# New issue orders for the attention steps of a cross-attention and ternary feed-forward kernel

**Trace summary.** The page is one execution under the profiler, slowest core; times in us unless marked ns, Lnnn a source line. Parts: engine busy times, 40 slices in busy tenths (PEclk is TensorE's granted clock), DMA queues, the critical chain, the costliest instruction groups (busy, mean ns, idle before and its releaser), DMA issues.

```text
span 1398.1 us, 31749 instructions
## 1 busy us (share of the span) xinstructions
PE 1217.5 (87%) x10460; PEld 851.4 (61%) x10460; DVE 1100.3 (79%) x2105; ACT 954.6 (68%) x2254; POOL 754.4 (54%) x531
## 2 busy tenths in 40 slices
PE   4367899999999999999999999999886759999997
PEld 2245676777777767767776777777665525445453
DVE  5756798888888988898888889888964348888885
ACT  1238877677677767777776777677777627777775
POOL 3475567677667767676776667677652011222221
PEclk9688999999999999999999999999987679999999
DMA  6214411111111111111111111111122111111110
GB/s 218 74 61 145 141 33 27 38 26 25 25 31 25 31 35 28 25 25 31 25 31 26 37 26 25 27 29 31 30 90 82 57 36 46 62 45 60 45 60 30
DMA packets 77579, 67.99 MB, mean 49 GB/s; under 512 B 49120, under 2 KB 57312, under 8 KB 77536
## 3 DMA queue, kind: packets, MB, share of 16 engines
q1 hardware_dynamic: 73024, 49.08, 12.8%
q10 hardware_dynamic: 4512, 18.36, 4.1%
HBM read 51.16 MB, written 16.25 MB: 48 GB/s over the span
## 4 chain that ended last, share of the span: by engine, by line
PE 48%; DVE 27%; issue 10%; ACT 10%; DMA 2%; POOL 2%; ACTq 1%; DVEq 0%; SPq 0%; POOLq 0%
PE PJ L560 29%; PE PT L669 7%; PE CTX L682 3%; PE Z L659 3%; DVE Kb L1298 3%; DVE WS L1532 3%; DVE nmax L1327 2%; ACT Zsq L1134 2%; DVE Qb L1279 2%; DVE Qb L1269 1%; DMA XC<-x_scratch 1%; ACT Pb L993 1%; DVE qvar L1273 1%; PE PJ L620 1%; PE PJ L600 1%
## 5 line engine op out<-in xcount | busy, mean ns | idle before, releaser
L438 POOL TENSOR_TENSOR kr<-kvar,half 128x16 f32<-128x16 f32 (+1 forms) x96 | 294.7, 3080 | 123.4 <-DVE kvar L1293 123.3
L993 ACT ACTIVATE Pb<-Z,nmax 100x345 f32<-100x345 f32 x512 | 276.4, 550 | 20.6 <-DVE SD L1322 14.5
L1005 ACT ACTIVATE PTs<-PT 128x400 f32<-128x400 f32 (+1 forms) x384 | 192.5, 501 | 87.7 <-PE PT L669 78.6
L669 PE MATMUL PT<-ident,Pb 100*128 100x100 f32 (+1 forms) x1536 | 211.7, 262 | 32.7 <-ACT PTs L1005 32.6
L1327 DVE TENSOR_REDUCE nmax<-Z 100x2 f32<-100x690 f32 x256 | 222.3, 869 | 16.4 <-PE Z L659 16.4
L669 PEld LDWEIGHTS PT<-ident,Pb 100*128 100x128 f32 (+1 forms) x1536 | 166.0, 151 | 81.8 <-ACT PTs L1005 38.0
L438 POOL TENSOR_TENSOR fs<-fs,half 128x1 f32<-128x1 f32 x75 | 41.3, 551 | 195.0 <-DVE fs L1507 111.7
L834 PE MATMUL Z<-W,XQT 128*128 128x512 fp8e4 (+1 forms) x600 | 129.7, 367 | 7.8 <-DVE WS L1532 6.2
L1286 DVE TENSOR_TENSOR Kb<-PJ,Bk 128x512 f32<-128x512 f32 (+1 forms) x96 | 65.9, 687 | 74.6 <-PE PJ L560 74.6
L438 POOL TENSOR_TENSOR qr<-qvar,half 100x16 f32<-100x16 f32 x32 | 94.7, 2960 | 48.9 <-DVE qvar L1275 48.9
L993 ACT ACTIVATION_READ_ACCUMULATOR Pb<-Z,nmax 100x1 f32 x512 | 105.2, 206 | 0.0
(11 more groups left out here) (212 smaller groups left out, 3180.9 us busy)
## 6 DMA issues: line engine op xcount, KB each, us to landing
Yf<-yT SPq DMA_DIRECT2D x32, 361.0 KB, 3.3
Xb<-x SPq DMA_DIRECT2D x32, 200.0 KB
x_scratch<-X SPq DMA_DIRECT2D x32, 200.0 KB
XC<-x_scratch SPq DMA_DIRECT2D x25, 256.0 KB, 2.7
out<-OUT SPq DMA_DIRECT2D x25, 256.0 KB, 2.0
RW<-w1r ACTq DMA_DIRECT2D x8, 704.0 KB, 4.4
RW<-w2r ACTq DMA_DIRECT2D x8, 704.0 KB, 4.1
RW<-w3r ACTq DMA_DIRECT2D x8, 704.0 KB, 4.2
```

The source lines that it names most:

```text
L438: pool.tensor_tensor(dst, src, half[0:rows, 0:n], ALU.pow).then_inc(ready, 1)
L669: mm = pe.transpose(PT[0:ROWS[c], j * S1:j * S1 + S1], Pb[0:S1, g % 2, j, c * P:c * P + ROWS[c]], ident[0:S1, 0:S1])
L993: act.activation(Pb[0:S1, g % 2, j, :], S[j][0:S1, 0:MAIN], ACT.Exp, bias=nmax[:, h:h + 1], accum_out=rsum[b[1] % 2][:, h:h + 1]).then_inc ...
L1005: act.activation(PTs[CH * (g % 2) + c][0:ROWS[c], :], PT[0:ROWS[c], 0:GROUP * S1], ACT.Copy).then_inc(pt_copied, 1)
```

**Starting point.**

| | before |
|---|---|
| time, median of 3 runs | 1400.22 us (1398.73 to 1405.31) |
| the profiled execution | 1400.06 us, span 1398.1 us |
| TensorE matmul busy | 1217.5 us (87%) |
| VectorE busy | 1100.3 us (79%) |
| ScalarE busy | 954.6 us (68%) |
| GpSimd busy | 754.4 us (54%) |
| from 300 to 1000 us: TensorE, VectorE busy in each 100 us | 93.3 to 94.9, 83.8 to 88.7 |
| granted TensorE clock, 300 to 1000 us | 0.97 to 1.00 |

**Computes.**

```python
def _L0_xattn_ref(x, y, Wq, bq, Wk, bk, Wv, bv, Wkv_dca, bkv_dca, ...):
    kv_dca = (y[:, -16:, :] @ Wkv_dca + bkv_dca).reshape(b, 16, 2, H, HD)
    k_dca = _ln(kv_dca[:, :, 0], kn_dca_w, kn_dca_b)
    q = _ln((x @ Wq + bq).reshape(b, s1, H, HD), qn_w, qn_b)
    kv = concatenate([y_main @ Wk + bk, y_main @ Wv + bv], -1).reshape(b, s2, H, 2 * HD)
    k, v = _ln(kv[..., :HD], kn_w, kn_b), kv[..., HD:]
    ctx = _attn(qT, kT, vT) + _attn(qT, k_dcaT, v_dcaT)      # two softmaxes, added
    return ctx @ Wo + bo
x = x + _L0_xattn_ref(_layernorm(x), ctx_1024, ...)          # x: (32, 100, 512), ctx: (32, 361, 256), 16 heads of 32
x = x + _L0_ffn_ref(_layernorm(x), w1, w2, w3)               # ternary weights, 8-bit activations, hidden 1408
```

**Modification.** The orders of all four engines in a step are rewritten. On ScalarE the second half of a batch entry's softmax moves into the next body, with the copies that follow it. The reciprocal row sums are still spread by a copy on VectorE. VectorE's casts (`high_...`) and scalings (`norm_...`) are placed beside GpSimd's powers. Five steps in place of three are unrolled in front of the loop, and the scale of the ternary weights is worked out at entry 3 in place of entry 1.

The diff is cut: the `freed(...)` lists are left out (marked), and in TensorE's, ScalarE's and VectorE's parts the line `if live(...):` in front of a call is not shown.

```diff
@@ -274,11 +274,11 @@
 
         def steps(eng, body):
 
-            for k in range(3):
+            for k in range(5):
                 body((0, k))
-            with eng.Fori(0, (BATCH - 6) // 2) as i:
-                body((i, 3))
-                body((i, 4))
+            with eng.Fori(0, (BATCH - 8) // 2) as i:
+                body((i, 5))
+                body((i, 6))
             for k in range(BATCH - 3, BATCH + 2):
                 body((0, k))
 
@@ -298,7 +298,7 @@
 
 
         SUMS = {0: range(0, 6), 1: range(6, 12)}
-        WEIGHED = (0, 1)
+        WEIGHED = (0, 3)
         TERNARY = {BATCH - 3: range(0, 4), BATCH - 2: range(4, 8), BATCH - 1: range(8, 12)}
 
         def rounded_in_front(b, g):
@@ -486,25 +486,26 @@
 
             def body(b):
                 prev2, prev, next1, next2, next3 = (shift(b, k) for k in (-2, -1, 1, 2, 3))
+                if live(prev):
+                    low_ctx(prev)
                 if live(next1):
                     low_q(next1)
-                    low_k(next1, 1)
-                if live(prev):
-                    low_ctx(prev)
                 if live(next2):
-                    k_norm(next2, 0)
+                    k_norm(next2, 1)
                 if live(next1):
                     low_k(next1, 2)
                 if live(next2):
-                    k_norm(next2, 1)
+                    low_k(next2, 0)
                     k_norm(next2, 2)
-                    low_k(next2, 0)
                 if live(next1):
                     residual(next1)
+                if live(next3):
+                    low_y(next3)
                 if live(next2):
                     q_norm(next2)
+                    low_k(next2, 1)
                 if live(next3):
-                    low_y(next3)
+                    k_norm(next3, 0)
                     x_norm(next3)
 
             for k in (-3, -2, -1):
@@ -715,83 +716,86 @@
                 A, B = (PJ[b[1] % 2], PJ[1 - b[1] % 2])
                     turn_p(prev, 2, 0)
+                    context(prev, 1)
...
+                    turn_k(next1, 0, A)
+                    turn_p(prev, 2, 1)
...
-                    project_k(next1, 2, A)
-                    turn_p(prev, 2, 1)
+                    project_k(next1, 2, B)
...
-                    project_o(prev2, B)
...
+                    project_o(prev2, A)
+                    turn_p(prev, 2, 2)
                     scores(b, 0)
-                    turn_p(prev, 2, 2)
...
-                    turn_k(next1, 0, A)
-                    context(prev, 1)
+                    turn_k(next1, 1, B)
                     turn_p(prev, 3, 0)
...
-                    project_q(next1, B)
...
+                    project_q(next1, A)
                     turn_p(prev, 3, 1)
...
+                    turn_d(prev, B)
                     context(prev, 2)
+                    scores(b, 1)
                     turn_p(prev, 3, 2)
...
-                    turn_k(next1, 1, A)
...
-                    turn_k(next1, 2, B)
+                    turn_k(next1, 2, A)
...
+                    turn_r(prev, B)
+                    context(prev, 3)
                     turn_p(b, 0, 0)
-                    scores(b, 1)
...
-                    turn_d(prev, A)
+                    context_d(prev)
...
+                    project_k(next2, 0, A)
                     turn_p(b, 0, 1)
-                    context(prev, 3)
-                    context_d(prev)
...
+                    project_v(next1, 0, B)
+                    scores(b, 2)
...
+                    turn_q(next1, A)
                     turn_p(b, 0, 2)
...
-                    project_v(next1, 0, B)
-                    scores(b, 2)
...
-                    turn_q(next1, A)
...
+                    project_v(next1, 1, B)
                     turn_p(b, 1, 0)
...
-                    turn_r(prev, B)
-                    context(b, 0)
...
-                    project_v(next1, 1, A)
...
+                    project_k(next2, 1, A)
                     turn_p(b, 1, 1)
...
-                    project_k(next2, 0, B)
...
-                    project_v(next1, 2, A)
+                    project_v(next1, 2, B)
                     scores(b, 3)
                     turn_p(b, 1, 2)
...
-                    turn_x(next2, B)
...
-                    project_k(next2, 1, A)
...
+                    turn_x(next2, A)
+                    context(b, 0)
 
             pe.wait_ge(dkt_high, DT)
             pe.wait_ge(bv_ready, 1)
@@ -1029,82 +1033,80 @@
             def body(b):
                 prev2, prev, next1, next2, next3 = (shift(b, k) for k in (-2, -1, 1, 2, 3))
                 A, B = (PJ[b[1] % 2], PJ[1 - b[1] % 2])
+                    square_k(next1, 0)
+                    copy_pt(prev, 0, 1)
+                    copy_v(b, 0, A)
+                    affine_q(b, B)
+                    copy_pt(prev, 0, 2)
+                    softmax(prev, 8)
+                    copy_v(b, 1, A)
+                    copy_pt(prev, 1, 0)
+                    softmax(prev, 9)
+                    softmax(prev, 10)
+                    softmax(prev, 11)
+                weight_pieces(prev, 2)
+                    copy_pt(prev, 1, 1)
+                    square_k(next1, 1)
+                    copy_pt(prev, 1, 2)
+                    copy_v(b, 2, A)
+                    high_x(next1, B)
+                    copy_pt(prev, 2, 0)
+                    softmax(prev, 12)
+                    affine_k(next1, 0, A)
+                    softmax(prev, 13)
+                    copy_pt(prev, 2, 1)
+                    softmax(prev, 14)
+                    square_k(next1, 2)
+                    softmax(prev, 15)
+                weight_pieces(prev, 3)
+                    copy_pt(prev, 2, 2)
                     softmax_dca(prev)
-                    copy_pt(prev, 2, 1)
-                    square_k(next1, 2)
-                    copy_pt(prev, 2, 2)
-                    affine_k(next1, 0, A)
+                    affine_k(next1, 1, B)
+                    copy_pt(prev, 3, 0)
                     softmax(b, 0)
-                    copy_pt(prev, 3, 0)
                     softmax(b, 1)
                     softmax(b, 2)
                     softmax(b, 3)
                 weight_pieces(b, 0)
                     copy_pt(prev, 3, 1)
+                    copy_d(prev, B)
                     square_q(next1)
                     copy_pt(prev, 3, 2)
-                    affine_k(next1, 1, A)
-                    copy_pt(b, 0, 0)
-                    affine_k(next1, 2, B)
-                    copy_d(prev, A)
-                    copy_pt(b, 0, 1)
+                    affine_k(next1, 2, A)
                     softmax(b, 4)
                     softmax(b, 5)
+                    copy_ctx(prev)
+                    copy_pt(b, 0, 0)
                     softmax(b, 6)
                     softmax(b, 7)
                 weight_pieces(b, 1)
-                    copy_pt(b, 0, 2)
-                    copy_v(next1, 0, B)
-                    copy_ctx(prev)
-                    affine_q(next1, A)
-                    copy_pt(b, 1, 0)
-                    softmax(b, 8)
-                    softmax(b, 9)
-                    copy_v(next1, 1, A)
-                    softmax(b, 10)
-                    softmax(b, 11)
-                weight_pieces(b, 2)
-                    copy_pt(b, 1, 1)
-                    square_k(next2, 0)
-                    copy_v(next1, 2, A)
-                    high_x(next2, B)
-                    copy_pt(b, 1, 2)
-                    softmax(b, 12)
-                    copy_pt(b, 2, 0)
-                    softmax(b, 13)
-                    square_k(next2, 1)
-                    softmax(b, 14)
-                    softmax(b, 15)
-                weight_pieces(b, 3)
 
             act.wait_ge(o_ready, 1)
             for k in (-3, -2, -1):
@@ -1389,80 +1391,82 @@
             def body(b):
                 prev2, prev, next1, next2, next3 = (shift(b, k) for k in (-2, -1, 1, 2, 3))
                 A, B = (PJ[b[1] % 2], PJ[1 - b[1] % 2])
-                    norm_k(next1, 0)
+                    dca_shift(prev)
+                    high_k(next1, 0)
+                    bias_k(next1, 2, B)
+                    norm_k(next1, 1)
+                    var_k(next1, 2)
-                    add_x(prev2, B)
+                    add_x(prev2, A)
                     copy_dca(b, 0)
                 clip_pieces(b, 0)
                     row_max(b, 0, 0)
-                    var_k(next1, 2)
-                    high_k(next1, 0)
                     row_max(b, 0, 1)
-                    norm_k(next1, 1)
-                    bias_q(next1, B)
+                    dca_scale(prev)
+                    bias_q(next1, A)
+                    spread_r(prev)
                     norm_k(next1, 2)
-                    dca_scale(prev)
-                    var_q(next1)
                     row_max(b, 1, 0)
                     copy_dca(b, 1)
-                    high_k(next1, 1)
+                    var_q(next1)
```

(201 more changed lines are left out.)

27 lines of the change are left out of this document (2 added, 25 removed).

**Outcome.** Change in run time: -2.9%.

The kernel after takes 1362.38 us (median of 4 runs, 1360.17 to 1364.42) against 1402.13 us of the kernel before on the same chip (median of 4 runs, 1398.73 to 1405.31). The ratio is 0.9708, with a 95% interval from 0.9682 to 0.9733. The profiled execution took 1362.68 us, with a span of 1360.9 us.

The account below looks back on a forecast made before the run. The prediction took TensorE to set the pace in the attention loop, busy about 94 of every 100 us. Two thirds of 2.1 us, 1.4 us in some 27 steps, gave 38 us, less a few for the ramp: 1366 us, range 1336 to 1404.

Parts of the forecast that it names:

- the place where TensorE stood still: Attention loop: TensorE waits at one place per step, for the normalised queries from VectorE, 1.51 us in a 30.4 us step.
- The size of what could be won: Attention loop: without the wait a step would be 28.3 us in place of 30.4 us, 2.1 us less.
- slow clock: TensorE's matmuls after the query wait: every second step pays about 1.2 us more, 0.6 us in the mean.
- What was won: Attention loop: 1.4 us saved in each of some 27 steps, 38 us together.
- The two thirds: Attention loop: the share of the 2.1 us a step taken as won, 1.4 us.
- More work between the query projection and the turning (transposing) of the queries: TensorE: a projection of keys and one of values come in between, about 10 us where 8.5 stood.
- Where the remaining third goes: Attention loop: the part of the 2.1 us not counted as won; the third key block may come up to 1 us late.
- the third key block: VectorE's key scaling behind the spread copy: may now come up to 1 us late.
- the walk through the new order: New step order followed: the queries are ready about when TensorE asks for them.
- Casts beside GpSimd's powers: VectorE in a step: the change moves casts beside powers; no size of its own given.
- The way to the other side: Attention loop: third key block, then queries, each 1.5 us late with slow clock; step 31.5 us, kernel 1430 us; slower: chance 0.19.
- The front: Ahead of the loop: the longer ramp takes a few us off the 38 us gain.

**Why the prediction was right, and where it was not.**

The prediction was 1366 us, between 1336 and 1404 us; measured were 1362.4 us, 2.9% less than before. The number is right to 4 us, and so is the place where TensorE stood still. The way from there to the number is right only in part, and that it met so closely is partly luck.

**The main cause.** TensorE stands still for less time in each step of the attention loop. Before, it waited 1.5 us a step for the scaled queries, because VectorE's spread of the reciprocal row sums, which stood just ahead of the query scaling, was held to 2.27 us by a GpSimd subtraction (the low part of y) beside it. After, that copy takes 0.43 us, and VectorE has the queries scaled 8.5 us after it starts on their bias, in place of 9.9 us. TensorE no longer waits for them; it waits 1.0 us for the scaling of the small softmax (the one over the 16 added keys), which is now held up itself. When in the old kernel nothing was changed but the start of that one subtraction, moved behind the query scaling, the copy fell to 0.43 us, the wait went, and the kernel took 1348.5 us in place of 1402.8: the whole gain of the change and 14 us more. The reverse, the subtraction put back beside the copy in the new order, was not tried.

**The size of what could be won** was right. The prediction put the step without any wait at 28.3 us, 2.1 us under 30.4 us (1.5 us of wait, 0.6 us of slow clock behind it). Measured without waits: 28.7 us in the old order and 28.1 us in the new one.

**What was won** came out near the forecast, 1.4 us in 27 steps. It is 1.48 us (30.76 to 29.28 us), in three parts: 0.7 us less standing still (1.75 to 1.04 us in the mean of the 27 steps), 0.5 us for the slow clock (in 10 of the 27 steps the matmuls took 1.3 us longer, at a mean granted clock of 0.95; in none after the change), and 0.3 us because the matmuls in the new order take 28.2 us in place of 28.5 us. The last part was not foreseen. The two thirds that the prediction counted of the 2.1 us were a discount, not worked out from the new order. And the prediction saw that the subtraction holds the spread copy up, but not that the change takes the subtraction away from it: it left the copy in the stretch and named other reasons.

**More work between the query projection and the turning (transposing) of the queries**, about 10 us where 8.5 us stood: right in direction, too large in size. From the end of the projection to the turning 10 us pass in both kernels. Before, 8.5 us of them were work and 1.5 us the wait; after, 9.0 us are work and 1.0 us the wait for the small softmax. So half a microsecond was added, not one and a half. In the run without any wait, at 1332 us, it was 8.8 us of work, and the queries were scaled 0.4 us ahead of the turning. There is little to spare: the query scaling itself is now held up (0.68 to 1.20 us), and with the turning put 2.1 us of work earlier in the new kernel, the wait for the queries was back at 1.64 us a step, and the kernel took 1454 us.

**Where the remaining third goes** was wrong. The prediction said that the third key block, scaled behind the spread copy, might come up to 1 us late. It came in time: the one wait of TensorE's matmuls from 300 to 900 us is for the scaling of the small softmax, 1.0 us in each step. The step that failed is the walk through the new order, which has no wait for the small softmax at all: the two operations of its scaling took 0.85 us together before, and take 2.3 us now, since they run beside two GpSimd operations back to back (the residual and the low part of y). With the low part of y taken before the third power of the keys, so that the power ran beside this scaling, the two took 0.6 us, the wait went, and the kernel took 1332.2 us.

**Casts beside GpSimd's powers**, which the prediction counted for the change, gave nothing that shows: from 300 to 900 us the cast of the keys takes 0.39 us in the mean before and after, that of the context 0.36 us and that of y 0.53 and 0.52 us. What became shorter were other operations that no longer run beside a subtraction: the shift of the small softmax, now beside a power, fell from 0.88 to 0.43 us, and the scaling of x from 1.19 to 0.53 us. But what the change took off at three places, 2.96 us a step, it mostly put on again at four others, 2.38 us.

**The way to the other side** was two waits a step, for the third key block and for the queries, with the slow clock behind them, and 1430 us. It did not come, but two waits with the slow clock behind them are real: with the turning of the queries put earlier, TensorE waited for the small softmax and for the queries, and 14 of the 27 steps took between 32.6 and 35.7 us.

**The front** cost 6.3 us until the first residual was added, in place of the few us foreseen. The five unrolled steps and the later scale of the weights alone, in the old kernel, gave 1400.2 us against 1402.8 us, so it is not they that carry the gain; there the first residual came 2.7 us later (169.3 in place of 166.6 us), in one profile of each, so the larger part of the 6.3 us goes with the new orders. Which of them causes it was not tried.

**What to carry to other kernels.**

When an operation is many times longer in one place than its size asks for, look at what the neighbouring engine does in just that time, before any order is rewritten: one wait on GpSimd gave 54 us here, more than the four new orders, which gave 40. Holding-up between two engines can move instead of going away: the change took 2.96 us a step off some of VectorE's operations and put 2.38 us on others. It need not stay, though: with GpSimd's subtraction moved once more, VectorE was busy for 24.4 us in a step in place of about 26. What counts first is that none of it stands in the chain that ends the bottleneck engine's wait. A hand walk through a new order should take each operation at its held-up length wherever a subtraction or addition over whole tiles on the other engine can fall beside it.

**What the runs showed of the hardware that was not expected.**

A GpSimd power did not hold VectorE up, although it takes long. In the kernel after, the shift of the small softmax, with two inputs in SBUF, takes 0.42 us wholly within a power of 3.14 us (the timelines of VectorE and GpSimd):

```profile
637.38 0.42 DVE L1335 TENSOR_TENSOR DS<-SD,dmax 100x256 f32<-100x256 f32 x1
...
635.05 3.14 POOL L438 TENSOR_TENSOR kr<-kvar,half 128x16 f32<-128x16 f32 x1 [2.47 <-DVE kvar L1295]
```

In the kernel before it took 0.88 us in the mean, and 0.97 us at 626.10 us, beside a subtraction of GpSimd. The Trainium skill (page "SBUF — State Buffer", section "Who interferes with whom") says that a VectorE instruction with two SBUF inputs contends with a GpSimd instruction that reads SBUF, and that the later of the two to start is blocked. By that rule the power, which reads SBUF too, would have blocked the shift; the measurement differs here, and decides.

Two GpSimd operations back to back can hold one VectorE instruction over both. In the kernel after, the product ahead of the small softmax's scaling starts under the first of them in each step, and in every second step it goes like this:

```profile
644.78 1.99 DVE L1347 TENSOR_TENSOR drat<-drec,rsum 100x16 f32<-100x16 f32 x1
...
643.75 1.29 POOL L458 TENSOR_TENSOR XBo<-Xb,Bo 100x512 f32<-100x512 f32 x1
645.00 1.74 POOL L435 TENSOR_TENSOR Y0low<-Yf,Y0high 128x722 fp32r<-128x722 f32 x1
```

This product (16 elements in each of 100 partitions), 0.18 us in the run at 1332 us where a power ran beside it, lasted until 646.77 us, past the end of the first (645.04 us) to that of the second (646.74 us). In the steps between it took 0.33 us and ended about where the second began, and the instruction behind it was held instead. Why it alternates is open. It also goes the other way: in the same kernel a key scaling that ran from 639.04 us kept its 0.68 us, and GpSimd's low part of the keys, which by the profile began at 638.85 us, took 1.92 us in place of 1.19 us elsewhere in that kernel. The profile's times on GpSimd are rough, so which of the two began first is not certain.

Short waits were followed by the lower clock in some steps and not in others. With one wait of 1.5 us a step, in the kernel before, 10 of 27 steps had a mean granted clock of 0.95; with one of 1.0 us, in the kernel after, none; with two of 1.64 and 1.16 us, in the run with the turning of the queries put earlier, 14 of 27, from 0.86 to 0.95. Why some steps of the same pattern lose the clock and others do not is open.
